# Weight pieces asked for ahead, and two steps taken bank by bank, at the seams of a two-branch encoder

### What does this kernel compute?

```python
def enc(W1, b1, g, be, W2, b2):                # x 1024x2048, W1 and W2 2048x2048
    h = gelu(_ln(x @ W1.T + b1, g, be))        # exact gelu
    return (h @ W2.T + b2).reshape(1024, 4, 512)
sr, si = enc(er_...), enc(ei_...)
# then: attention of 8 heads over the 4 states of a row (sr and si as real and imaginary part),
# output layers, pairwise phases weighted by the embeddings e, a norm, two measuring layers,
# a post layer -> z
h = relu(concat([z, r_x]) @ W_top1 + b_top1)
y = relu(h @ W_top2 + b_top2) @ W_top3
```

### Which lines change?

The ring of weight slots and its semaphores are shared by the two stages, and the first stage's last act on that queue is to ask for the first four pieces of the second layers. ScalarE does one gelu of a column at the end of the first stage. The semaphores for stored rows are counted by row block instead of by quarter and row block. In each half pass the last two steps are taken together, bank by bank: bank f gets the products of both steps before bank f + 1 gets any. The copies out of these banks are put one step sooner in the order of ScalarE and of VectorE.

```diff
 
+def second_piece(g, br, kt, f, n):
+
+    half = kt % 2 * 256
+    return g.w_second[br * 8 + f:br * 8 + f + n, kt // 2].rearrange("c p x -> p c x")[:, :, half:half + 256]
+
+
...
@@ -133,12 +139,13 @@
         sums = s.sb("sums", [P, 2, 3 * W])
         bias = s.sb("bias", [P, 4 * W])
         shift = s.sb("shift", [P, 2 * TT])
+        junk = s.sb("junk", [P, 1])
         x_loaded = [s.sem(f"x_loaded{i}") for i in range(KH)]
         zeroed = s.sem("zeroed")
         made = s.sem("made")
         cols_in = s.sem("cols_in")
         bias_in = s.sem("bias_in")
-        w_loaded = [s.sem(f"w_loaded{i}") for i in range(RW)]
+        w_loaded = g.ring_in
         x_summed = s.sem("x_summed")
         w_summed = s.sem("w_summed")
         high = s.sem("high")
@@ -150,7 +157,8 @@
         shift_done = s.sem("shift_done")
         normed = s.sem("normed")
         stats_done = s.sem("stats_done")
-        g.spent = [*w_loaded, zeroed, made, cols_in, bias_in, x_summed, w_summed, high, split, used, bank_full, c_made, stats_done, top_read, shift_done, normed]
+        g.spent = [zeroed, made, cols_in, bias_in, x_summed, w_summed, high, split, used, bank_full, c_made, stats_done, top_read, shift_done, normed]
+        g.ring_base = first_piece(ALL)
         block = s.ctx.enter_context(nc.Block(no_gpsimd_drain=True))
 
...
                 load_w(n, wraw[:, n % RW, 0:W], g.w_first[CHUNKS_A - 1, k])
+            for i in range(RW):
+                n = first_piece(ALL) + i
+                load_w(n, wraw[:, n % RW, 0:2 * HW].rearrange("p (c x) -> p c x", c=2),
+                       second_piece(g, 0, i % 2 * KH + i // 2, 4, 2))
...
-                                           g.h_stored[q * TH + t], 16)
+                                           g.h_stored[half * TH + t], 16)
 
...
                 act.activation(hi[:, st % R, 2 * W:3 * W], wraw[:, n % RW, 0:W], ACT.Copy).then_inc(high, 1)
-            for q in range(4):
+            act.activation(junk[:, :], g.tiny[:, :], ACT.Gelu)
+            for half in range(2):
                 for t in range(TH):
-                    act.wait_ge(g.h_stored[q * TH + t], 32 if q < 2 else 16)
+                    act.wait_ge(g.h_stored[half * TH + t], 64 if half == 0 else 32)
             for j in range(2):
                 src = g.h_scr[0, :, :, j * HW:j * HW + HW]
...
+                            dve.wait_ge(g.h_stored[q // 2 * TH + t], 32 * br)
                             if br == 1:
...
+                dve.wait_ge(g.h_stored[TH + t // 2], 64)
                 dve.tensor_tensor(hst[:, t, :], g.ps[:, t, :], bias[:, 0:W], ALU.add).then_inc(top_read, 1)
...
     def first_piece(st):
-        return sum(len(W_OF[parts(i)[1]]) for i in range(st))
+        return g.ring_base + sum(len(W_OF[parts(i)[1]]) for i in range(st))
 
...
         sx = g.sx
-        w_loaded = [s.sem(f"w_loaded{i}") for i in range(RW)]
+        w_loaded, base = g.ring_in, g.ring_base
...
                     n = first_piece(st) + i
-                    c = br * 8 + 4 * a + (0 if p is None else 2 * p)
+                    if n < base + RW:
+                        continue
                     cs = 4 if p is None else 2
-                    kt = k + KH * b
-                    src = g.w_second[c:c + cs, kt // 2].rearrange("c p x -> p c x")[:, :, (kt % 2) * HW:(kt % 2) * HW + HW]
-                    if n >= RW:
-                        freed(n - RW)
+                    src = second_piece(g, br, k + KH * b, 4 * a + (0 if p is None else 2 * p), cs)
+                    freed(n - RW)
                     sp.dma_start(wraw[:, n % RW, 0:cs * HW].rearrange("p (c x) -> p c x", c=cs), src).then_inc(w_loaded[n % RW], 16)
...
                         e = last_step(br, m)
-                        if m == 0 and st == e - KH + 3:
+                        if m == 0 and st == e - KH + 2:
                             for f in range(TH):
                                 open_quad(br, 0, f, TH + f)
-                        if m == 0 and st == e + 3:
+                        if m == 0 and st == e + 2:
                             for f in range(TH, KH):
                                 open_quad(br, 0, f, f)
...
 
-            for q in range(4):
-                for t in range(TH):
-                    act.wait_ge(g.h_stored[q * TH + t], 32)
+            for i in range(2 * TH):
+                act.wait_ge(g.h_stored[i], 64)
...
                         e = last_step(br, m)
-                        if m == 0 and st == e - KH + 2:
+                        if m == 0 and st == e - KH + 1:
                             for f in range(TH):
                                 open_negated(br, 0, f, TH + f)
-                        if m == 0 and st == e + 2:
+                        if m == 0 and st == e + 1:
                             for f in range(TH, KH):
                                 open_negated(br, 0, f, f)
...
 
-            for q in (0, 3):
-                for t in range(TH):
-                    dve.wait_ge(g.h_stored[q * TH + t], 32)
+            for i in range(2 * TH):
+                dve.wait_ge(g.h_stored[i], 64)
...
 
-            def half_step(st):
+            def half_bank(st, f):
                 br, m, p, k = parts(st)
                 pe.wait_ge(split, st + 1)
-                for f in range(TH):
-                    if k == 0 and p == 1:
-                        pe.wait_ge(c_made, begun(br, 0) + f + 1)
-                    elif k == 0 and br == 1:
-                        pe.wait_ge(c_made, begun(1, 0) - TH + 2 + f // 2 + 1)
-                    ins = product(st % R, TH + f, f, k == 0, k == KH - 1)
-                    if k == KH - 1:
-                        ins.then_inc(bank_full, 1)
-                if k < KH - 1:
+                if k == 0 and p == 1:
+                    pe.wait_ge(c_made, begun(br, 0) + f + 1)
+                elif k == 0 and br == 1:
+                    pe.wait_ge(c_made, begun(1, 0) - TH + 2 + f // 2 + 1)
+                ins = product(st % R, TH + f, f, k == 0, k == KH - 1)
+                if k == KH - 1:
+                    ins.then_inc(bank_full, 1)
+                elif f == TH - 1:
                     ins.then_inc(used, 1)
...
                 if p is not None:
-                    half_step(st)
+                    if k < KH - 2:
+                        for f in range(TH):
+                            half_bank(st, f)
+                    elif k == KH - 1:
+                        for f in range(TH):
+                            half_bank(st - 1, f)
+                            half_bank(st, f)
                     if i + 2 < KI:
                         turn(br, i + 2)
...
         g.w_split = s.sem("w_split")
-        g.h_stored = [s.sem(f"h_stored{i}") for i in range(4 * TH)]
+        g.h_stored = [s.sem(f"h_stored{i}") for i in range(2 * TH)]
+        g.ring_in = [s.sem(f"ring_in{i}") for i in range(4)]
         g.top_stored = [s.sem(f"top_stored{i}") for i in range(TT)]
```

More of the change, by code:

```diff
@@ L365, in gather @@
                             dve.wait_ge(bias_in, 16 * (br + 1))
-                            dve.wait_ge(g.h_stored[q * TH + t], 16 * br)
+                            dve.wait_ge(g.h_stored[q // 2 * TH + t], 32 * br)
                             if br == 1:
@@ L425, in _ @@
                 dve.wait_ge(bank_full, 2 * NM * TH + t + 1)
-                dve.wait_ge(g.h_stored[2 * TH + t // 2], 32)
+                dve.wait_ge(g.h_stored[TH + t // 2], 64)
                 dve.tensor_tensor(hst[:, t, :], g.ps[:, t, :], bias[:, 0:W], ALU.add).then_inc(top_read, 1)
```

### What did one profiled run look like?

The page is one execution under the profiler, slowest core; times in us unless marked ns, Lnnn a source line. Parts: engine busy times, 40 slices in busy tenths (PEclk is TensorE's granted clock), DMA queues, the critical chain, the costliest instruction groups (busy, mean ns, idle before and its releaser), DMA issues. The chain is left out here.

```text
span 2886.5 us, 41908 instructions
## 1 busy us (share of the span) xinstructions
PE 2774.6 (96%) x15552; PEld 2388.8 (83%) x15552; DVE 2057.7 (71%) x3172; ACT 1290.7 (45%) x1936; POOL 139.9 (5%) x177
## 2 busy tenths in 40 slices
PE   8999999998999999999899999999999899999797
PEld 6888888887788877888799999999999877778686
DVE  5687778773568766688667667766766759999863
ACT  3222432243533244343455545555554655555543
POOL 1000100001001010010101001000000000000000
PEclk9999999999999999999999999999999999999899
DMA  6555565544746867287622232232233454344300
GB/s 248 190 204 187 184 212 186 202 149 160 243 137 216 272 240 256 86 291 265 217 61 59 78 97 58 72 90 71 58 89 86 128 150 99 92 114 125 107 35 11
DMA packets 493712, 420.37 MB, mean 146 GB/s; under 512 B 282272, under 2 KB 397088, under 8 KB 493344
## 3 DMA queue, kind: packets, MB, share of 16 engines
q1 hardware_dynamic: 459168, 341.20, 38.9%
q0 software_dynamic: 17792, 60.89, 5.6%
q10 hardware_dynamic: 16640, 16.78, 1.8%
HBM read 328.62 MB, written 90.18 MB: 145 GB/s over the span
## 5 line engine op out<-in xcount | busy, mean ns | idle before, releaser
L54 PE MATMUL banks<-a_hi 128*128 128x512 f32 x1024 | 399.2, 390 | 13.2 <-DVE a_lo L354 13.2
L55 PE MATMUL banks<-a_lo,a_hi 128*128 128x512 f32 x1024 | 398.8, 389 | 0.0
L56 PE MATMUL banks<-a_hi,a_lo 128*128 128x512 f32 x1024 | 398.8, 389 | 0.0
L54 PE MATMUL banks<-b_hi 128*128 128x512 f32 x896 | 357.0, 398 | 25.6 <-DVE b_lo L775 15.1
L55 PE MATMUL banks<-b_lo,b_hi 128*128 128x512 f32 x896 | 352.6, 394 | 0.0
L56 PE MATMUL banks<-b_hi,b_lo 128*128 128x512 f32 x896 | 352.5, 393 | 0.0
L54 PE MATMUL banks<-sx,g_hi 128*128 128x256 f32 x1024 | 293.5, 287 | 6.3 <-DMA sx<-s_scr 4.5
L56 PE MATMUL banks<-sx,g_lo 128*128 128x256 f32 x1024 | 290.8, 284 | 0.0
L55 PE MATMUL banks<-sx,g_hi 128*128 128x256 f32 x1024 | 290.7, 284 | 0.0
L1626 DVE TENSOR_SCALAR t_ks<-banks,cols 64x256 f32<-64x256 f32 x512 | 236.4, 482 | 51.8 <-PE banks L56 44.5
L54 PEld LDWEIGHTS banks<-a_hi 128*128 128x128 f32 x1024 | 192.6, 188 | 53.5 <-DVE a_lo L354 13.5
(11 more groups left out here) (201 smaller groups left out, 5638.8 us busy)
## 6 DMA issues: line engine op xcount, KB each, us to landing
w_ring<-w_first SPq DMA_DIRECT2D x192, 512.0 KB, 4.2
w_ring<-w_second SPq DMA_DIRECT2D x160, 512.0 KB, 4.8
sx<-s_scr SPq DMA_DIRECT2D x64, 512.0 KB, 4.5
a_scr<-t_at SPq DMA_DIRECT2D x256, 128.0 KB, 2.1
s_axng<-a_scr SPq DMA_DIRECT2D x64, 512.0 KB, 5.3
g_wraw<-w_pieces SPq DMA_DIRECT2D x74, 256.0 KB, 4.5
c<-h_scr ACTq DMA_DIRECT2D x16, 1024.0 KB, 6.7
w_ring<-w_second SPq DMA_DIRECT2D x64, 256.0 KB, 4.9
```

The source lines that it names most:

```text
L54: mm(out, ahi, bhi, start=first, stop=False, **more)
L55: mm(out, ahi, blo, start=False, stop=False, **more)
L56: return mm(out, alo, bhi, start=False, stop=last, **more)
```

### How fast was the old version?

| what | value |
|---|---|
| time before, median of 3 runs | 2894.48 us (2890.81 to 2894.53) |
| profiled execution, its own time | 2888.65 us |
| its span | 2886.5 us |
| TensorE (PE) busy | 2774.6 us, 96% |
| VectorE (DVE) busy | 2057.7 us, 71% |
| ScalarE (ACT) busy | 1290.7 us, 45% |
| mean granted TensorE clock | 0.986 |
| first stage ends, second layers begin | about 711 us |
| a step of a half pass, 12 matmuls from 783.93 us, until TensorE is idle | 3.0 us |
| a round of eight transposes (L856) | 1.03 us |
| idle of TensorE at a copy of the second half pass (DVE c L782), each branch | 0.6 us |

### What was predicted before the run?

The prediction took TensorE, busy for 96% of the span, to bound the kernel. Its terms, -4 - 9.8 + 3.4, gave about -10 us, leaned to -9 us: 2885.5 us, with a range from 2879 to 2893.5 us.

### Did it help?

The kernel needs nearly the same time, 0.19% less.

The changed kernel takes 2889.0 us (median of 20 executions; 2881.54 to 2894.33), the kernel before 2892.79 us (median of 20; 2889.89 to 2895.89). The ratio of the times is 0.9981, with an interval from 0.9975 to 0.9987: 5.5 us or 0.19% less, between 3.8 and 7.2 us. Forecast were 2885.5 us, in a range from 2879 to 2893.5 us.

A forecast was written before the change was run, and what follows sets the result against it.

The forecast's parts named there:

- TensorE bounds the kernel, so its waits count: Whole kernel: TensorE is busy for 96% of the span, so time taken from its waits should shorten the whole.
- Pieces and table ahead, 4 us off: Turn to the second layers: with weight pieces and gelu table there in advance, the first product starts 4 us sooner.
- End of the first half pass, once per branch, 4.9 us off each: There, bank by bank, the copies' wait and slow step go, 6.9 us off; a new wait costs about 2 us.
- The wait of 2 us forecast for the last low part: End of the first half pass: the last step's operands are wanted sooner, a new wait of about 2 us.
- End of the second half pass, once per branch, 1.7 us more each: There the 0.59 us wait becomes 2.9 us, while a like wait of 0.6 us for a copy goes.
- The sum of -10 us, corrected to -9: Whole kernel: -4 - 9.8 + 3.4, about -10 us; leaned to -9 as new waits may bring the lower clock.
- two slow steps behind the copies' waits that would go: First half passes' ends: the twelve matmuls after the copies' wait, at clock 0.50, cost some 2.5 us more per branch.
- 1 us back for new waits that bring the lower clock: Half passes' ends: new waits may lower the clock for a step, 2.5 us each; hence -9 instead of -10 us.

### Why the time came out in the range, with a smaller gain than the sum

The main cause of the measured outcome: the pieces and the gelu asked for ahead give the gain, and the half-pass part cancels itself. With the first part alone the kernel took 2888.1 us against 2894.15 us before (ratio 0.9982, or 5.2 us less); with the second part alone 2892.8 us (0.9994, no difference inside its interval); with both 2889.0 us (0.9981, or 5.5 us less; the interval runs from 3.8 to 7.2 us). In the second part the sooner copies are worth a good deal, and the bank order (the last two steps of a half pass taken bank by bank) eats it up: with the bank order alone undone the kernel took 2876.5 us, ratio 0.9932 or 19.7 us less than before. That is 11.6 us less than without the sooner copies as well (2888.1 us), and 12.5 us less than with the bank order (2889.0 us).

- TensorE bounds the kernel, so its waits count: right. It is busy for 96% of the span in both kernels. From the first transposes of the second layers to the end of both branches' half passes, the eight traces' lengths of 428.4 to 445.7 us are its waits (of 0.4 us or more), half of its time at half clock (estimated from the granted clock in windows of 10 us), and a rest of 407 to 409 us.
- Pieces and table ahead, 4 us off: right in kind, a little small. The first product's wait fell from 6.78 to 3.07 us, and 5.2 us came off with this part alone. What came on top of the wait is clock where it held: in the first trace of the changed kernel TensorE ran that first step at the full clock, where before it was at 0.50 to 0.65; in a second trace of the same kernel the full clock was lost again (0.72 from 715 to 727 us). The gelu's table load of 1.28 us now stands at 699.45 us, inside the first stage. This length agrees with the Trainium skill, "ScalarE: Activation LUTs", section "What ACT_TABLE_LOAD costs", which has some 1283 ns for the load.
- End of the first half pass, once per branch, 4.9 us off each: the size was right in the traces, the credit was not. The wait of 4.41 us for the copies and the slow step behind it went. From the transposes behind the first step to those behind the ninth it is 37.65 us before and 32.63 after in the first branch (34.58 in a second trace), and 43.37 and 38.27 in the second branch. The wait of 2 us forecast for the last low part came as 2.32 us in the first branch; in the second it came as 1.63 us for rows not yet back from memory, ahead of the transposes, and 0.47 us for a low part. But the prediction had the bank order take the copies' wait away. With the steps whole and only the copies one step sooner, the first branch's stretch takes 32.03 us and the wait for a copy is 0.80 us: it is the copies' place that does it.
- End of the second half pass, once per branch, 1.7 us more each: the wait was right (forecast 2.9 us, measured 2.96), its price too low. From the last transposes of the first branch to the first of the second the time grew from 269.95 to 272.62 us, 2.7 us, with the clock at 0.83 over 10 us from this wait on. With the bank order in this half pass alone the kernel took 2883.65 us (0.9965) against 2876.52 us (0.9932) without it: some 7 us by the medians, 9.5 us by the ratios.
- The sum of -10 us, corrected to -9: the measured 5.5 us lie inside the range, and the term that was mis-sized is the clock. The sum has 5.4 us of waits, 5 us for two slow steps behind the copies' waits that would go, and 1 us back for new waits that bring the lower clock: 4 us for the clock in all. In the trace of the shortest execution the stretch of both branches shrank by 10.4 us, of which waits are 4.6 us and the clock some 6.9 us (27.4 us at half clock before, 13.6 after), while the rest grew by 1.1 us. In a second execution it shrank by 4.9 us, waits 5.0 and clock 0.1 (27.2 us at half clock). The waits came out a little under the forecast both times; the clock gave 6.9 us in one execution and 0.1 in the other, and the measured 5.5 us are nearer to the second. Two traces of the changed kernel and one of the kernel before show that the clock's part can be that different, and not how often. That the first trace's 10.4 us are just the forecast sum is luck.
- Part by part the sum did not hold. It gave 4 us to the pieces and the gelu and 6.4 us to the half passes; alone they brought 5.2 us and 1.7 us (between 4.3 less and 0.9 more), and the second brought nothing measurable on top of the first.

That gaps between matmuls, there from waits for loads, bring TensorE back to its lower rate, each time anew, is what the Trainium skill has, "TensorE: Matmul & The Clock Gate", section "HAM oscillation — how this bites in real kernels". The second trace agrees, with a granted clock of 0.72 around the wait of 3.07 us; the first, with 1.00 around the same wait, does not, and there the measurement decides.

What stays open: how much of the bank order's cost falls on each end. By the ratios the two ends add up to what both cost together (3.8 and 9.5 us, against 13.6 to 14.2); by the medians 4 us are missing (1.5 and 7.1, against 12.5). The interval of each of these ratios reaches some 3 us or more to either side, so neither is shown. Nor were the pieces and the table tried apart. The trace before has the order, though: ScalarE, done with its first gelu, stood idle for 2.52 us until the weight sum was there.

```profile
718.81 0.63 ACT L679 ACTIVATE b_hi<-x_all 128x512 fp32r<-128x512 f32 x1 [2.52 <-DVE b_sums L762]
```

So as long as the pieces came late, the table load of 1.28 us held up nothing; by estimate from these rows, some 2.5 us of the 3.7 us are the pieces', and the load's come only with them.

### What carries over to other kernels?

Before reordering products so that buffers fill one by one, look at whether the waiting copies are merely too late in their own engine's order: here moving them one step sooner took 11.6 us off, and the reordering gave 12.5 us back, since it drew the last step's operands forward to a point where they were not ready. When two steps are interleaved, the second's operands are needed after one bank's work instead of after a whole step; subtract that from the time they take, and each such difference is a new wait. And price a wait in a matmul-bound stretch at its length plus a share of a step at half clock, from more than one trace of the same kernel.

### What did the runs show of the hardware that was not expected?

The granted clock differs between executions at waits of identical length: around waits of 3.07 and 2.3 us it stayed at 1.00 in one trace of the changed kernel and was 0.72 and 0.86 over 12 us in the other. It can also fall after TensorE has resumed: behind the wait of 2.96 us the third and fourth matmul of the changed kernel start 0.23 us after the one before them, the fifth 0.32 us, and from the sixth on they start 0.43 us apart.

```profile
780.32 0.40 PE L56 MATMUL banks<-b_hi,b_lo 128*128 128x512 f32 x1
780.55 0.52 PE L54 MATMUL banks<-b_hi 128*128 128x512 f32 x1
780.87 0.63 PE L55 MATMUL banks<-b_lo,b_hi 128*128 128x512 f32 x1
781.30 0.63 PE L56 MATMUL banks<-b_hi,b_lo 128*128 128x512 f32 x1
```

Over 20 executions of the changed kernel the mean clock ran from 0.982 in the longest (2894.33 us) to 0.988 in the shortest (2881.54 us), and the one with the trace was the shortest.
